# Token attention and packed linear layer in one loop over batches, with heads in adjacent rows and the exponentials summed by halves on GpSimd

## The edit

The two blocks become one loop over batches with four extra rounds. The rows of `q` are sorted by head on load, so that four heads fill 32 adjacent rows: scores are 16 products with 32 rows and 128 columns each, values are four products that write 32 rows each. Maximum, subtraction and exponential handle a whole batch (2048 columns) in one instruction. The sum of the exponentials is a chain of five additions on GpSimd. The division moves behind the value product: the reciprocals are spread on ScalarE, transposed on TensorE and multiplied on VectorE. Both normalisings move from VectorE to GpSimd. The masks are applied to keys and values of all batches at once on VectorE. A few earlier loads share a semaphore, and one weight and two small constants of the attention are loaded in 16 pieces each.

```diff
-def token_attention(k, dram, a):
+def token_attention_and_packed_linear(k, dram, a, f3, out):
...
+    T_BANK, Q_BANK, PV_BANK, OUT_BANK = 4, 5, 6, 7
+        spread_k = k.sb(ctx, "a3_spread_k", [P, NB, HJ, NK])
+        spread_v = k.sb(ctx, "a3_spread_v", [P, NB, J, HJ, HD])
+        prob = k.sb(ctx, "a3_prob", [P, 2, J, T, HJ, NK])
+        inv = k.sb(ctx, "a3_inv", [P, 2, T, J, HJ])
+        partial = k.sb(ctx, "a3_partial", [P, J * T * HJ, NK // 2])
+        inv_wide = k.sb(ctx, "a3_inv_wide", [P, T, P])
+        invT = k.sb(ctx, "a3_invT", [P, D])
+        o = k.sb(ctx, "a3_o", [P, D])
...
         @block.gpsimd
...
+            def query_rows(b):
+                pool.wait_ge(k.rstd_ready, NB * 6 + b + 1)
+                after_first(pool, S["q_ready"], b - 1)
+                nc.gpsimd.tensor_scalar(k.xn[:, b % 2, :], k.x[:, b, :], k.meanvar[:, b, 0:1], k.rstd[:, b:b + 1],
+                                        ALU.subtract, ALU.mult).then_inc(k.xn_ready, 1)
+            def linear_rows(b):
+                k.row_rstd(pool, link, 7, b)
+                pool.wait_ge(k.rstd_ready, NB * 7 + b + 1)
+                after_first(pool, F["xt_ready"], b - 1)
+                nc.gpsimd.tensor_scalar(rows[:, b % 2, :].rearrange("p (s r) -> p r s", s=NIB),
+                                        k.x[:, b, :].rearrange("p (r s) -> p r s", s=NIB), k.meanvar[:, b, 0:1],
+                                        k.rstd[:, b:b + 1], ALU.subtract, ALU.mult).then_inc(F["rows_ready"], 1)
+            def add_keys(b):
+                pool.wait_ge(S["exp_ready"], b + 1)
+                after_first(pool, S["inv_ready"], b)
+                keys = prob[:, b % 2, :, :, :, :].rearrange("p j t h k -> p (j t h) k")
+                width = NK // 2
+                while width > 1:
+                    link(nc.gpsimd.tensor_tensor(partial[:, :, 0:width], keys[:, :, 0:width],
+                                                 keys[:, :, width:2 * width], ALU.add))
+                    keys, width = partial, width // 2
+                nc.gpsimd.tensor_tensor(total[:, :].unsqueeze(2), partial[:, :, 0:1], partial[:, :, 1:2], ALU.add).then_inc(S["summed"], 1)
+            query_rows(0)
+            query_rows(1)
+            for i in ITERATIONS:
+                if i < NB:
+                    add_keys(i)
+                if i + 2 < NB:
+                    query_rows(i + 2)
+                if 0 <= i - 2 < NB:
+                    linear_rows(i - 2)
             k.pool_count = link.n
         @block.tensor
...
+            def query(b):
+                pe.wait_ge(k.xn_ready, NB * 6 + b + 1)
+                after_first(pe, S["it_copied"], b - 1)
+                after_first(pe, S["q_copied"], b)
+                mm(ps[:, Q_BANK, :], wqk[:, 0, :], k.xn[:, b % 2, :], start=True, stop=True)\
+                    .then_inc(S["q_ready"], 1)
+            def scores(b):
+                pe.wait_ge(S["q_copied"], b + 1)
+                after_first(pe, S["shifted"], b)
+                for t in range(T):
+                    for j in range(J):
+                        part = slice(ROW * j, ROW * (j + 1))
+                        last = mm(ps[:, j, t * P:(t + 1) * P], q[part, b % 2, t * P:(t + 1) * P],
+                                  spread_k[part, b, :, :].rearrange("p h k -> p (h k)"), start=True, stop=True)
+                last.then_inc(S["s_ready"], 1)
+            def turn(b, t):
+                n = T * b + t
+                if t == 0:
+                    pe.wait_ge(S["exp_ready"], b + 1)
+                after_first(pe, S["pt_copied"], n)
+                for j in range(J):
+                    last = nc.tensor.transpose(ps[:, T_BANK, j * P:(j + 1) * P],
+                                               prob[:, b % 2, j, t, :, :].rearrange("p h k -> p (h k)"), k.ident[:, :])
+                last.then_inc(S["pt_ready"], 1)
+            def turn_inverse(b):
+                pe.wait_ge(S["inv_spread"], b + 1)
+                pe.wait_ge(S["q_copied"], min(b + 2, NB))
+                for t in range(T):
+                    last = nc.tensor.transpose(ps[:, Q_BANK, t * P:(t + 1) * P],
+                                               inv_wide[:, t, :], k.ident[:, :])
+                last.then_inc(S["it_ready"], 1)
+            def attend(b):
+                pe.wait_ge(S["pt_copied"], T * (b + 1))
+                after_first(pe, S["o_ready"], b)
+                for j in range(J):
+                    last = mm(ps[ROW * j:ROW * (j + 1), PV_BANK, :],
+                              spread_v[:, b, j, :, :].rearrange("p h d -> p (h d)"), probT[:, b % 2, j, :],
+                              start=True, stop=True)
+                last.then_inc(S["pv_ready"], 1)
+            def output(b):
+                pe.wait_ge(S["o_ready"], b + 1)
+                after_first(pe, F["out_copied"], b - 1)
+                mm(ps[:, OUT_BANK, :], wm[:, :], o[:, :], start=True, stop=True).then_inc(S["out_ready"], 1)
+            def turn_rows(b):
+                pe.wait_ge(F["rows_ready"], b + 1)
+                after_first(pe, F["out_copied"], b)
+                pe.wait_ge(S["added"], min(b + 2, NB))
+                k.transpose4(OUT_BANK, rows[:, b % 2, :]).then_inc(F["xt_ready"], 1)
+            def linear(b):
+                pe.wait_ge(F["xt_copied"], b + 1)
+                for j in range(C):
+                    last = mm(ps[:, OUT_BANK, :], xT[:, b % 2, j, :], wt[:, j, :], start=j == 0, stop=j == C - 1)
+                last.then_inc(F["out_ready"], 1)
...
+            query(0)
+            pe.wait_ge(S["spread"], 3)
             scores(0)
+            query(1)
+            for i in ITERATIONS:
+                if 0 <= i - 1 < NB:
+                    turn(i - 1, 0)
+                    turn_inverse(i - 1)
+                    turn(i - 1, 1)
+                    turn(i - 1, 2)
+                    if i + 1 < NB:
+                        query(i + 1)
+                    turn(i - 1, 3)
+                    attend(i - 1)
+                if i + 1 < NB:
+                    scores(i + 1)
+                if 0 <= i - 3 < NB:
+                    turn_rows(i - 3)
+                    linear(i - 3)
+                if 0 <= i - 1 < NB:
+                    output(i - 1)
         @block.scalar
...
+            def spread_inverse(b):
+                act.wait_ge(S["inv_ready"], b + 1)
+                after_first(act, S["it_ready"], b)
+                nc.scalar.copy(inv_wide[:, :, :].rearrange("p t (j d) -> p (t j) d", d=HD),
+                               inv[:, b % 2, :, :, :].rearrange("p t j h -> p (t j h)").unsqueeze(2)
+                               .to_broadcast([P, T * H, HD])).then_inc(S["inv_spread"], 1)
+            def turned(b, t):
+                act.wait_ge(S["pt_ready"], T * b + t + 1)
+                if t == 0:
+                    after_first(act, S["pv_ready"], b - 1)
+                nc.scalar.copy(probT[:, b % 2, :, t * P:(t + 1) * P],
+                               ps[:, T_BANK, :].rearrange("p (j n) -> p j n", j=J)).then_inc(S["pt_copied"], 1)
+            def inverse_turned(b):
+                act.wait_ge(S["it_ready"], b + 1)
+                after_first(act, S["o_ready"], b)
+                nc.scalar.copy(invT[:, :], ps[:, Q_BANK, :]).then_inc(S["it_copied"], 1)
             k.arrived(act, "a3_consts")
             query(0)
+            query(1)
+            for i in ITERATIONS:
+                if 0 <= i - 1 < NB:
+                    spread_inverse(i - 1)
+                    turned(i - 1, 0)
+                    inverse_turned(i - 1)
+                    turned(i - 1, 1)
+                    turned(i - 1, 2)
+                    if i + 1 < NB:
+                        query(i + 1)
+                    turned(i - 1, 3)
+                if i < NB:
+                    act.wait_ge(S["shifted"], i + 1)
+                    p = prob[:, i % 2, :, :, :, :].rearrange("p j t h k -> p (j t h k)")
+                    nc.scalar.activation(p, p, ACT.Exp, scale=scale).then_inc(S["exp_ready"], 1)
+                if 0 <= i - 3 < NB:
+                    b = i - 3
+                    act.wait_ge(F["xt_ready"], b + 1)
+                    after_first(act, F["out_ready"], b - 1)
+                    nc.scalar.copy(xT[:, b % 2, :, :].rearrange("p c t -> p (c t)"), ps[:, OUT_BANK, :])\
+                      .then_inc(F["xt_copied"], 1)
+                    act.wait_ge(F["out_ready"], b + 1)
+                    after_first(act, F["added"], b - 1)
+                    nc.scalar.copy(y[:, b % 2, :], ps[:, OUT_BANK, :]).then_inc(F["out_copied"], 1)
         @block.vector
...
+            def shift(b):
+                s = ps[:, 0:J, :].rearrange("p j (n k) -> p (j n) k", k=NK)
+                dve.wait_ge(S["s_ready"], b + 1)
+                link(nc.vector.tensor_reduce(top[:, :], s, AX.X, ALU.max))
+                after_first(dve, S["pt_ready"], T * (b - 1))
```

(190 more changed lines are left out.)

149 lines of the change are left out of this document (22 added, 127 removed).

## What the kernel has to compute

```python
def _L3_xattn_ref(query, key, value, Wq, bq, Wk, bk, Wv, bv, proj_k, proj_v, Wm, bm):
    # B, D, N = 8, 128, 512: the 128 rows are the channels here, the 512 columns its positions; H, K = 16 heads, 32 keys; HD = 8
    q = _conv1x1(query, Wq, bq)                      # Wq @ query[b] + bq
    k = jnp.einsum('bdn,nk->bdk', _conv1x1(key, Wk, bk), proj_k)
    v = jnp.einsum('bdn,nk->bdk', _conv1x1(value, Wv, bv), proj_v)
    q, k, v = (a.reshape(b, HD, H, -1) for a in (q, k, v))
    scores = jnp.einsum('bdhn,bdhk->bhnk', q, k) / HD ** 0.5
    prob = jax.nn.softmax(scores, axis=-1)
    x = jnp.einsum('bhnk,bdhk->bdhn', prob, v)
    return _conv1x1(x.reshape(b, HD * H, -1), Wm, bm)

def _L3_ffn_ref(x, qweight, qzeros, scales, bias):
    W = dequantize(qweight, qzeros, scales)          # int4 words to float16
    return jnp.einsum('bsi,io->bso', x.astype(jnp.float16), W) + bias

x = x + _L3_xattn_ref(_layernorm(x), ctx, ctx, ...)
x = x + _L3_ffn_ref(_layernorm(x), ...)
```

## Baseline

| of the kernel before | |
|---|---|
| median of three runs | 1399.69 us |
| the profiled execution: its span | 1396.9 us |
| busy over the span: TensorE, VectorE, ScalarE, GpSimd | 1260.3, 927.6, 425.8, 503.8 us |
| 1280 to 1300 us (attention): TensorE, VectorE, ScalarE, GpSimd busy | 18.35, 17.89, 9.98, 10.89 of 20 us |
| granted TensorE clock, 1240 to 1280 us, as a share of full speed | 0.72 and 0.69 |
| granted TensorE clock, 1280 to 1360 us | 1.00 |
| first score product of the attention | 1265.8 us |
| first normalising of the packed linear layer | 1374.9 us |
| last output transfer issued, time to landing | 1394.5 us, 2.0 us |

### One profiled run, no edit

How to read it: one execution, slowest core, us unless ns; L and a number is a source line. 1 busy time by engine, 2 the same in 40 slices (tenths; PEclk the granted TensorE clock), 3 DMA queues, 4 the chain that set the end, 5 groups by cost and what they waited for, 6 DMA issues and landing times. The chain is left out here.

```text
span 1396.9 us, 16940 instructions
## 1 busy us (share of the span) xinstructions
PE 1260.3 (90%) x5528; PEld 883.3 (63%) x5528; DVE 927.6 (66%) x1623; ACT 425.8 (30%) x1107; POOL 503.8 (36%) x451
## 2 busy tenths in 40 slices
PE   5995789889999999999999999759999799788986
PEld 4852486467777777777777777546788455344443
DVE  5249775477677767777767777645555588565885
ACT  4132302113323233232332323336231344203443
POOL 3212554454443434444344342103111024443550
PEclk9998998999999999999999999979999999987998
DMA  5000013010100101010100100032000300000001
GB/s 220 0 0 0 1 36 139 23 46 31 33 29 31 30 30 31 29 38 23 38 30 23 38 23 1 0 147 97 0 0 1 124 1 1 0 0 0 1 1 60
DMA packets 21207, 47.36 MB, mean 34 GB/s; under 512 B 3937, under 2 KB 4706, under 8 KB 19618
## 3 DMA queue, kind: packets, MB, share of 16 engines
q1 hardware_dynamic: 21154, 46.69, 9.8%
HBM read 44.59 MB, written 2.10 MB: 33 GB/s over the span
## 5 line engine op out<-in xcount | busy, mean ns | idle before, releaser
L779 POOL TENSOR_TENSOR a_qT<-a_turned 128x512 f32<-128x512 f32 x64 | 81.5, 1273 | 271.2 <-DVE a_turned L998 271.2
L937 ACT ACTIVATE a_prob<-ps,a_bias 128x128 f32<-128x128 f32 x256 | 90.4, 365 | 174.8 <-DVE a_bias L1027 174.8
L39 PE MATMUL ps<-a_wo,a_oT 128*128 (+1 forms) x256 | 112.6, 440 | 10.7 <-DVE a_oT L51 10.7
L1020 DVE COPY_PREDICATED ps<-a_hidden,a_fill 128x512 f32<-128x512 int32 x64 | 71.7, 1120 | 66.1 <-issue 65.5
L39 PE MATMUL ps<-a_xT,a_wq 128*128 128x512 f32 x256 | 112.1, 438 | 0.2 <-DVE a_xT L51 0.2
L41 PE MATMUL ps<-a_wo,a_oT 128*128 (+1 forms) x256 | 102.3, 400 | 0.0
L41 PE MATMUL ps<-a_xT,a_wq 128*128 128x512 f32 x256 | 101.7, 397 | 0.0
L40 PE MATMUL ps<-a_xT,a_wq 128*128 128x512 f32 x256 | 101.7, 397 | 0.0
L40 PE MATMUL ps<-a_wo,a_oT 128*128 (+1 forms) x256 | 101.3, 396 | 0.0
L879 PEld LDWEIGHTS ps<-a_kT,a_qT 128*128 128x128 f32 x512 | 66.5, 193 | 41.4 <-issue 38.7
L121 POOL TENSOR_SCALAR varpe<-meanvar 128x1 f32<-128x1 f32 x64 | 28.8, 450 | 163.9 <-DVE meanvar L116 163.9
(11 more groups left out here) (308 smaller groups left out, 3069.6 us busy)
## 6 DMA issues: line engine op xcount, KB each, us to landing
a_piece<-in_a_wq SPq DMA_DIRECT2D x32, 256.0 KB, 2.6
a_piece<-in_a_wo SPq DMA_DIRECT2D x32, 256.0 KB, 3.0
f_whole<-in_f_w SPq DMA_DIRECT2D x6, 1024.0 KB, 5.4
ctxT<-in_ctxT SPq DMA_DIRECT2D x2, 1024.0 KB, 7.8
x<-in_x SPq DMA_DIRECT2D x8, 256.0 KB, 11.4
f_w<-in_f_w SPq DMA_DIRECT2D x2, 1024.0 KB, 7.5
a_wk<-in_a_wk SPq DMA_DIRECT2D x8, 256.0 KB, 2.7
a_wv<-in_a_wv SPq DMA_DIRECT2D x1, 2048.0 KB, 12.9
```

Of the source, the lines that this page charges most:

```text
L39: nc.tensor.matmul(out, weights[HI], moving[HI], start=first, stop=False)
L779: nc.gpsimd.tensor_tensor(dst, turned[:, slot, 0, :], turned[:, slot, 1, :], ALU.add)\
L937: nc.scalar.activation(prob[:, slot, h, :], ps[:, S_BANK, h * P:(h + 1) * P], ACT.Exp, bias=bias[:, slot, h:h + 1], scale=scale, accum_out ...
L1020: nc.vector.copy_predicated(scores, hidden[:, b, :].unsqueeze(1).to_broadcast([P, R, P]), fill[:, :].unsqueeze(1).to_broadcast([P, R, P])) ...
```

## Expected

A ring through the GpSimd sum, with TensorE work in line, was to set the pace: start 1279.5, rounds of 20, 15.2 and five of 16.6 to 1403, tail 18: 1421, plus 2.8 for the median; likeliest 1423 us, range 1404 to 1442.

## Timing with the edit

Slower: a run takes 2.9% more time than it did.

The changed kernel takes 1441.32 us (median of four runs, 1438.7 to 1441.56), the kernel before 1401.58 us in the runs beside it: the ratio is 1.0286, with a 95% interval of 1.0259 to 1.0313. The change costs some 40 us. The profiled execution has a span of 1439.3 us where it had 1396.9 us, 42.4 us more.

A forecast was written before the change was run, and what follows sets the result against it.

The forecast's parts named there:

- the ring: In the attention loop, exponential, GpSimd sum, reciprocal, divide, output product and transposes follow in series from batch to batch: 15 us.
- The length of the tree: Five dependent additions on GpSimd over 1024 to 64 columns, with links between them: 5.5 us per batch.
- The last step of the round's price: Value products, scores and linear layer in line on TensorE raise a batch's time from 15 to 16.6 us.
- The start: First transpose of the probabilities at 1279.5 us, since the first shift is four tiles wide.
- The first round: From the first batch's first transpose of the probabilities to the second batch's: 20 us.
- The tail: After the last transposes, about 18 us instead of 32, as only one batch of the linear layer is left.
- one way to a faster kernel: Score and value products overlap on TensorE and the GpSimd sum takes 2.5 us: rounds 12 us, kernel about 1391 us.

## Looking back

### Why the prediction was right about the ring and short by 18 us

The prediction was 1423 us, slower than before by 23 us; the measured median is 1441.3 us, slower by 40 and inside the stated range of 1404 to 1442 us, but only by 0.7 us. The main cause of the loss is the sum of the exponentials as five dependent additions on GpSimd (the tree), in a ring of work that every batch has to pass: with the sum put back to one reduction on VectorE, and nothing else altered, the kernel took 1406.7 us, 35 us less. The second cause is a stall of TensorE behind 48 small transfers: with the sorted tensors in 3 transfers instead, it took 1431.4 us, 10 us less. With both edits it took 1392.2 us, slightly under the kernel before.

- **The ring was foreseen and is there.** The forecast said that the exponential of a batch stands behind the copies of the batch before, that tree, reciprocal, divide and output product follow in series, and that only then may TensorE turn (transpose) the probabilities of the next batch. The chain of waits runs through exactly these, 16.55 us from one exponential to the next, and the mean of seven rounds is 16.5 us. Moving only the divide of the batch before ahead of the reciprocal, so that the output product no longer waits for the tree, took 19 us off (1422.8 us).
- **The length of the tree was right.** 5.5 us was estimated from two rows of GpSimd; 5.4 us was measured.
- **The last step of the round's price was right by luck.** The forecast put the ring at 15 us and then raised it to 16.6 us, on the ground that value products, scores and linear layer stand in line on TensorE. That bound does not exist: at the higher clock 16 score products in four groups of 32 rows take 1.17 us together, and four value products into separate columns of the array 1.06 us, where I had charged as much as before (16 products of 128 columns, four of 512). TensorE waits 3 to 6 us per round for the divide, and eight more products per round in that pause changed next to nothing (1437.8 us). What made the ring longer than 15 us was TensorE's clock, which I left out. Waiting that much, the engine was granted 0.67 to 0.83 of full speed, a mix of 1.2 and 2.4 GHz, and on the ring the output product took 2.07 us instead of 1.1 and four transposes up to 1.1 instead of 0.66 us. By the parts of one round: reciprocal, divide and output product 3.2 us where 2.2 were priced, turns and copies 6.1 where 5.6 were, the rest within 0.1. Two errors, one for each side, nearly cancelled.
- **The clock makes a long wait dearer than it looks.** With the reduction on VectorE, 3.1 us shorter than the tree, 4.5 us came off the mean round, since the clock came back to 1.00. In the kernel with the divide moved, rounds at a clock of 0.66 to 0.69 took 15.3 to 15.5 us and rounds at 1.00 took 13.1 us. In the changed kernel itself one round took 18.2 us where its neighbours took 16.5: in it the query product ran at the lower level too (1.7 us on the ring instead of 0.9).
- **The start was missed.** The forecast put the first turn at 1279.5 us, "since the first shift is four tiles wide" (the subtraction of the maximum, now over a whole batch), and looked at nothing ahead of the attention. It came at 1288.4 us. The loads belong to the change: splitting three tensors by head makes 48 transfers, issued 0.34 us apart from one queue, all on the semaphore for which TensorE waits in the autocorrelation, 12.7 us long where it had been 2.0. The start of the loop itself was cheaper than forecast: with 3 transfers the first turn came at 1275.5 us, in an execution that was some 2 us ahead before the loads. This is the step that failed, and the largest piece of the miss.
- **The first round was forecast too short.** From the first turn of the first batch to that of the second the forecast had 20 us; it took 23.7 (1288.4 to 1312.1 us), with TensorE at a granted clock of 0.67 to 0.74 in that stretch. The second took 16.1 us where 15.2 were forecast, the five after it 16.8 in the mean where 16.6 were. No run was made on the first round alone.
- **The tail** was put at about 18 us from the end of the last turns and took 20.6 us (1418.7 to 1439.3 us), with its first products at the low clock.

The miss of 18.3 us in the profiled span (1439.3 against 1421) is therefore 8.9 us at the start, 6.5 us in the rounds up to the end of the last turns (130.3 against 123.8 us), of which 3.7 are the first round, and 2.9 us in the tail. The forecast named one way to a faster kernel, at about 1391 us: overlapping products and a tree of 2.5 us. The first came true. The second did not on GpSimd, but a single reduction on VectorE takes 2.29 us, and with it the round did fall to the 12 us named there; with the stall taken out as well the kernel took 1392.2 us.

The Trainium skill, in "TensorE: Matmul & The Clock Gate", Part 3 (packing small matmuls), says that matmuls whose tile positions differ run concurrently in the array, with a measured speedup of 3.07 for four products of 32 rows. The trace agrees that they overlap: the scores of a batch fell from 4.5 us busy (36.2 / 8) to 1.4 us (11.2 / 8), a factor of 3.2 with the low clock in it, and 1.17 us at the higher level make 3.9. These are 16 products of 128 columns against four of 512 before, so the factor is not the page's measurement repeated.

### What to carry to other kernels

Moving work to an idle engine helps only if the result isn't awaited at once. The sum took 2.3 us on VectorE and 5.4 us on GpSimd, and in a ring in which no other engine had work to put in between, the difference was paid in every round, with the clock's share on top. Before such a move, follow one batch through all queues and add up what lies between two of its exponentials; when that sum exceeds the busiest engine's work, the ring is the bound. Count the transfers too: a tensor loaded in 16 pieces costs 16 issues on its queue, and a semaphore shared with something needed early turns them into a wait.

### What the runs showed of the hardware

- A `tensor_scalar` of 128x512 with two per-row operands takes 2.07 us on GpSimd (2.55 us when it also reorders the columns), against 0.54 us on VectorE (the median), and is slower there than the 1.25 us of an addition of two tensors of that size. It lies off the ring in the rounds.
- A transfer of 0.1 KB holds the issuing queue as long as one of 4 KB does: 0.34 us from one issue to the next for both. The Trainium skill says in "DMA: Bandwidth & Descriptors", section "Issuing engines are not separate DMA queues", that the sequencer's time to initiate a transfer "is usually small relative to the DMA itself". For one transfer that holds here too (0.34 us, and 1.3 us from the start of the last issue to TensorE going on), but not for the sum: 48 issues one behind the other held the queue for 16.5 us, and taking 45 of them away made the kernel 10 us faster.
- The granted clock did not rise when TensorE's busy time went from 11.15 to 15.66 of 20 us by filling one pause (it was 0.78 and 0.79), but stood at 1.00 with 14.45 us busy in the kernel that sums on VectorE. Busy time in a stretch of 20 us does not tell the clock.
